# A transformer layer on eight cores: attention blocks in a new order, weight bounds on GpSimd, constants beside the x tiles, last tiles one by one

**Profile.** The page is one execution under the profiler, slowest core; times in us unless marked ns, Lnnn a source line. Parts: engine busy times, 40 slices in busy tenths (PEclk is TensorE's granted clock), DMA queues, the critical chain, the costliest instruction groups (busy, mean ns, idle before and its releaser), DMA issues. The chain is left out here.

```text
span 2696.8 us, 46170 instructions; the slowest of 8 cores (2685.0 to 2696.8 us)
## 1 busy us (share of the span) xinstructions
PE 2327.1 (86%) x14630; PEld 1043.1 (39%) x14630; DVE 1824.1 (68%) x2605; ACT 1776.2 (66%) x1812; POOL 611.1 (23%) x553
## 2 busy tenths in 40 slices
PE   4998888888775979999789899999987787999986
PEld 2443333333233434444334344444432343444432
DVE  4667777777587777887757355555546867777773
ACT  1198888888846755556221899999995676555531
POOL 1100001333355002243541000000003600232345
PEclk9999999999888989999999999999999898999998
DMA  7643333454633311121355100000012431111112
GB/s 158 111 140 130 123 126 127 147 143 139 198 117 126 118 48 55 63 76 66 96 162 105 26 14 16 17 17 17 17 48 79 141 133 47 56 63 71 64 62 78
DMA packets 76611, 238.81 MB, mean 89 GB/s; under 512 B 8032, under 2 KB 16352, under 8 KB 76128
## 3 DMA queue, kind: packets, MB, share of 16 engines
q0 software_dynamic: 41696, 126.36, 16.4%
q1 hardware_dynamic: 34688, 109.51, 11.9%
HBM read 210.94 MB, written 42.21 MB: 94 GB/s over the span
## 5 line engine op out<-in xcount | busy, mean ns | idle before, releaser
L760 ACT ACTIVATE s_pt<-psc,s_bnd 128x1024 bf16<-128x1024 f32 x1024 | 1065.0, 1120 | 137.1 <-PE psa L467 83.9
L467 PE MATMUL psa<-s_pt,s_vsb 64*128 64x512 bf16 (+1 forms) x4056 | 669.3, 387 | 63.5 <-DVE s_ivfm L665 62.0
L1171 PE MATMUL psc<-s_w2q,s_gact 128*128 128x512 fp8e4 x2048 | 457.9, 383 | 23.1 <-POOL s_gact L1427 14.0
L448 PE MATMUL psc<-s_qk 64*128 64x512 bf16 x2048 | 414.5, 385 | 62.9 <-ACT s_pt L760 53.7
L1382 ACT ACTIVATE s_gact<-s_hb,cb_sb,cw_sb 128x512 bf16<-128x512 bf16 x256 | 187.5, 803 | 304.7 <-DVE s_hb L1234 304.7
L387 PE MATMUL psb<-s_xn,s_xqfm 64*128 64x512 bf16 x1744 | 348.9, 379 | 12.0 <-DVE s_bnd L627 11.7
L1427 POOL CAST s_gact<-s_yi 128x1024 bf16<-128x1024 int16 x128 | 181.1, 1442 | 677.6 <-DVE s_yi L1298 677.5
L467 PEld LDWEIGHTS psa<-s_pt,s_vsb 64*128 64x128 bf16 (+1 forms) x4056 | 198.6, 100 | 289.9 <-issue 241.4
L1171 PEld LDWEIGHTS psc<-s_w2q,s_gact 128*128 128x128 bf16 x2048 | 201.7, 99 | 271.2 <-issue 36.8
L1136 PE MATMUL psa<-s_xqfm,s_w1g 128*128 128x512 bf16 x1024 | 244.5, 391 | 19.7 <-DVE s_sgb L1290 10.7
L590 DVE RECIPROCAL s_ivfm<-s_ivfm 128x512 f32<-128x512 f32 x64 | 214.2, 3346 | 41.7 <-DMA s_ivfm<-sums 41.7
(11 more groups left out here) (128 smaller groups left out, 2767.7 us busy)
## 6 DMA issues: line engine op xcount, KB each, us to landing
s_wst<-w_t POOLq DMA_DIRECT2D x64, 1024.0 KB, 6.0
s_w1g<-w1q SPq DMA_DIRECT2D x64, 512.0 KB, 3.2
s_wst<-x SPq DMA_DIRECT2D x32, 512.0 KB, 4.1
s_ivfm<-sums SPq DMA_DIRECT2D x128, 128.0 KB, 2.9
s_xb<-x SPq DMA_DIRECT2D x32, 512.0 KB, 3.9
x2scr<-s_xb SPq DMA_DIRECT2D x32, 512.0 KB, 2.6
s_x2b<-x2scr POOLq DMA_DIRECT2D x16, 1024.0 KB, 5.2
out<-s_x2b POOLq DMA_DIRECT2D x32, 512.0 KB, 3.8
```

The source lines that it names most:

```text
L448: ins = t_.matmul(scp[t % 2][:, h * 512:(h + 1) * 512], kbuf(p)[r, kt * 128:kt * 128 + 128], qbuf(p)[r, qb * 512:qb * 512 + 512], start=Tr ...
L467: ins = t_.matmul(acc[0:out, h * 512:(h + 1) * 512], vsb[rows, v1:v2], exps(t)[rows, h * 512:(h + 1) * 512], start=(kt == 0 and r == 0), s ...
L760: a.activation(exps(t), scp[t % 2][:], AF.Exp, bias=small(p, 13)).then_inc(ex)
L1171: ins = t.matmul(fps[:, f0:f0 + 512], gact[:, g0:g0 + 128], w2q[:, c * D + nb * 512:c * D + (nb + 1) * 512], start=(c == 0), stop=(c == HC ...
```

**Timings so far.**

| What | us |
|---|---|
| Time before, median of 3 runs | 2808.72 (2699.75 to 2936.07) |
| The profiled execution: its own time | 2698.32 |
| The profiled execution: span of the slowest core | 2696.8 |
| TensorE (PE) matmuls busy | 2327.1 (86%) |
| VectorE (DVE) busy | 1824.1 (68%) |
| ScalarE (ACT) busy | 1776.2 (66%) |
| GpSimd (POOL) busy | 611.1 (23%) |
| The exponentials (L760), 1024 of them | 1065.0 busy |

**Reference program.**

```python
# x: 16 sequences of 2048 x 1024; 16 heads of 64; hidden size 4096
x = x + _layernorm(attn(_layernorm(x), wq, bq, wk, bk, wv, bv, wo, bo))
x = x + _layernorm(ffn(_layernorm(x), w1, conv_w, conv_b, w2))
# attn: softmax(q k^T / sqrt(64)) v, heads joined, @ wo.T + bo
# ffn:  bit_linear(silu(depthwise_conv3(bit_linear(x, w1))), w2)
def bit_linear(x, w):        # forward values
    return einsum('bsd,hd->bsh', act_quant(x), weight_quant(w))
def act_quant(x):            # one scale for each row
    scale = 127.0 / clip(max(abs(x)), 1e-05)
    return clip(round(x * scale), -128, 127) / scale
def weight_quant(w):         # one scale for the whole matrix
    scale = 1.0 / clip(mean(abs(w)), 1e-05)
    return clip(round(w * scale), -1, 1) / scale
```

**Patch.** Attention: the projection rounds get other places within a block, the exponentials a fifth buffer, the accumulator is taken in one copy of 128 rows in place of two, and VectorE's list has a new order in which one weight unit follows the take. `to_ternary` writes integers bounded from above; the bound from below is a new GpSimd instruction in `store_f8`. Start: the constants are loaded in the same block as the x tiles, and the value weights in two halves. End: the last two tiles of the second sequence's FFN are done one after the other, the last tile's normalisation, sum and store in halves.

```diff
@@ _p0 (a block of its own ahead of all else) becomes class Constants @@
-        @blk.sync
-        def _(sp):
-            for a, b in [("eye16", "eye16"), ("eye32", "eye32"), ("bq_l", "bq"),
-                         ("bk_l", "bk"), ("cw_l", "cw"), ("cb_l", "cb")]:
-                sp.dma_start(sb[b][:], dr[a][:]).then_inc(cst, 16)
-            sp.wait_ge(cst, 96)
...
+    def load_eye(self, sp):
+        sp.dma_start(self.sb["eye16"][:], self.dr["eye16"][:]).then_inc(self.eye, 16)
...
@@ _attention @@
-    ROUNDS = [(0, 1), (1, 2), (3, 1), (4, 2), (6, 1), (7, 2), (9, 2), (11, 1), (12, 2), (14, 2)] + [(0, 0)] * 6
+    ROUNDS = {9: (0, 2), 10: (2, 2), 11: (4, 1), 12: (5, 2), 13: (7, 1), 14: (8, 2), 15: (10, 1),
+              0: (11, 1), 1: (12, 2), 2: (14, 1), 3: (15, 1)}
...
-        return pt[:, (t % 4) * 1024:(t % 4) * 1024 + 1024]
+        return pt[:, (t % 5) * 1024:(t % 5) * 1024 + 1024]
...
         def load_x(i):
             if i == 4:
-                sp.wait_ge(wv_in, 16)
+                if s == 0:
+                    consts.load(sp)
+                sp.wait_ge(wv_a, 16)
...
-        g.dma_start(wv.rearrange("p (dc he) -> p dc he", dc=DC),
-                    dr["wv_t"][:].rearrange("(dc p) he -> p dc he", p=128)
-                    ).then_inc(wv_in, 16)
+        for nb, done in enumerate((wv_a, wv_b)):
+            g.dma_start(wv.rearrange("p (dc he) -> p dc he", dc=DC)[:, :, nb * 512:(nb + 1) * 512],
+                        dr["wv_t"][:, nb * 512:(nb + 1) * 512].rearrange("(dc p) he -> p dc he", p=128)
+                        ).then_inc(done, 16)
...
         def store_f8(u):
-            g.wait_ge(w_int, 2 * u + 2)
+            g.wait_ge(w_int, u + 1)
             if u >= 2:
                 g.wait_ge(w_st[u % 2], 16 * (u // 2))
-            g.tensor_copy(final(u), wr8[:], saturate=False).then_inc(w_f8)
+            g.tensor_scalar_max(raw(u).bitcast(I32), raw(u).bitcast(I32), -1).then_inc(w_low)
+            g.wait_ge(w_low, u + 1)
+            g.tensor_copy(final(u), raw(u).bitcast(I32), saturate=False).then_inc(w_f8)
...
@@ take(b), on VectorE @@
-            for h in range(2):
-                v.wait_ge(av, 16 * b + 16)
-                rows = 128 if h else 65
-                v.tensor_copy(ivr[0:rows, h * 512:(h + 1) * 512],
-                              acc[0:rows, h * 512:(h + 1) * 512]).then_inc(taken)
+            v.wait_ge(av, 16 * b + 16)
+            v.tensor_copy(ivr[:, 0:1024], acc[:]).then_inc(taken)
...
         def to_ternary(u):
-            v.tensor_scalar(raw(k), raw(k), sb["swcol"][:, u // 16:u // 16 + 1], 1.0,
+            v.tensor_scalar(raw(k).bitcast(I32), raw(k), sb["swcol"][:, u // 16:u // 16 + 1], 1.0,
                             ALU.mult, ALU.min).then_inc(w_int)
-            v.wait_ge(w_int, 2 * u + 1)
-            if u >= 1:
-                v.wait_ge(w_f8, u)
-            v.tensor_scalar_max(wr8[:], raw(k), -1.0).then_inc(w_int)
...
@@ VectorE's list in the steps @@
             if t % 16 == 0 and t:
                 take(t // 16 - 1)
-            if t % 16 == 2 and p + 1 < NPAIR:
-                qk_evac(8 * (p + 1) + u // 16 * 2)
-                qk_evac(8 * (p + 1) + u // 16 * 2 + 1)
-            if t % 16 == 6 and p + 1 < NPAIR:
-                largest(8 * (p + 1) + u // 16 * 2)
-                largest(8 * (p + 1) + u // 16 * 2 + 1)
...
-            if t % 16 == 10 and t > 16:
-                invert(v, t // 16 - 1)
-                scale(v, t // 16 - 1)
-            if s == 0 and t < T:
...
-                if t % 16 in (7, 13):
-                    w = t // 16 * 2 + (t % 16 == 13)
-                    if t < T // 2:
-                        magnitude(w)
-                    else:
-                        to_ternary(w - 32)
+            k, nb = t % 16, u // 16
+            if s == 0 and k == 1 and t < T // 2:
+                magnitude(t // 16 * 2)
+            elif s == 0 and k == 1 and t > T // 2 + 16:
+                to_ternary(t // 16 * 2 - 32)
+            if k == 4 and p + 1 < NPAIR:
+                qk_evac(8 * (p + 1) + 2 * nb)
+                qk_evac(8 * (p + 1) + 2 * nb + 1)
+            if k == 7 and p + 1 < NPAIR:
+                largest(8 * (p + 1) + 2 * nb)
+                largest(8 * (p + 1) + 2 * nb + 1)
...
+            if k == 9 and t > 16:
+                invert(v, t // 16 - 1)
...
+            if k == 9 and t > 16:
                 scale(v, t // 16 - 1)
...
+            if s == 0 and k == 12 and t < T // 2:
+                magnitude(t // 16 * 2 + 1)
+            elif s == 0 and k == 12:
+                if t < T // 2 + 16:
+                    to_ternary(0)
+                to_ternary(t // 16 * 2 - 31)
...
@@ scalar(a): the exponentials @@
-            if t >= 4:
-                a.wait_ge(av, t - 3)
+            if t >= 5:
+                a.wait_ge(av, t - 4)
...
@@ _p5_ffn: TensorE, last pair of tiles of the second sequence @@
+            def last_pair():
+                for j in range(2):
+                    for kk in range(4):
+                        if j == 0:
+                            t.wait_ge(cst, 2 * (NW - 4 + kk) + 2)
+                        if j == 0 and kk == 0:
+                            t.wait_ge(cpd, NQ - 1)
+                        for c in range(8 * kk, 8 * kk + 8):
+                            g0 = c * 512 + 256 + j * 128
+                            for nb in range(2):
+                                f0 = j * D + nb * 512
+                                ins = t.matmul(fps[:, f0:f0 + 512], gact[:, g0:g0 + 128],
+                                               w2q[:, c * D + nb * 512:c * D + (nb + 1) * 512],
+                                               start=(c == 0), stop=(c == HC - 1))
+                    ins.then_inc(sl)
...
```

More of the change, by code:

```diff
@@ L108, in build_nc @@
     w1g = [ctx.place(s, "w1g", [128, 2 * 4096], F8) for s in range(SEQS)]
-    front = [Attention(ctx, s, xqfm[s], wo[s], attn[s], ivfm[s]) for s in range(SEQS)]
+    consts = Constants(ctx)
+    front = [Attention(ctx, s, xqfm[s], wo[s], attn[s], ivfm[s], consts) for s in range(SEQS)]
     middle = [Projection(ctx, s, attn[s], wo[s], xqfm[s], ivfm[s], w1g[s], front[s]) for s in range(SEQS)]
     with nc.Block() as blk:
-        first_half(blk, front[0], middle[0])
+        first_half(blk, consts, front[0], middle[0])
     _p5_ffn(ctx, 0, xqfm[0], ivfm[0], w1g[0], front[1], middle[1])
@@ L353, in gpsimd @@
                 load_w(j + 1)
-            if j % 8 == 6 and j < 62:
+            if j % 8 == 7 and j < 63:
                 bound_root(j // 8 + 1)
@@ L421, in weight_totals, with values @@
                       wsum[:, 32:34], start=True, stop=True).then_inc(w_tot)
-        def values(tt):
+        def values(tt, nb0=0, nb1=2):
             ps = scp[tt % 2]
@@ L430, in values @@
             for dc in range(DC):
-                for nb in range(2):
+                for nb in range(nb0, nb1):
                     ins = t_.matmul(ps[:, nb * 512:(nb + 1) * 512],
@@ L451, in scores, with v_weights @@
             ins.then_inc(sc)
+        def v_weights(t, h, rows):
+            v0 = (t % 16 * NPAIR + t // 64) * 129 + h
+            return vsb[rows, v0:v0 + 128]
         def attv_round(t, r):
-            p, kt = t // 64, t % 16
+            kt = t % 16
             if r == 0:
@@ L465, in attv_round @@
                 h = half ^ swapped
-                out, v1, v2 = (128, v0 + 1, v0 + 129) if h else (65, v0, v0 + 65)
-                ins = t_.matmul(acc[0:out, h * 512:(h + 1) * 512], vsb[rows, v1:v2],
+                ins = t_.matmul(acc[:, h * 512:(h + 1) * 512], v_weights(t, h, rows),
                                 exps(t)[rows, h * 512:(h + 1) * 512],
@@ L504, in tensor @@
             if i == 2:
-                t_.wait_ge(wv_in, 16)
-            if 2 <= i < NT + 2:
+                t_.wait_ge(wv_a, 16)
+                values(0, 0, 1)
+            elif i == 3:
+                values(1, 0, 1)
+                t_.wait_ge(wv_b, 16)
+                values(0, 1, 2)
+                values(1, 1, 2)
+            elif 2 <= i < NT + 2:
                 values(i - 2)
@@ L513, in tensor @@
         t_.wait_ge(sq_max, 8)
-        for dc in range(6):
+        for dc in range(5):
             for proj in range(2):
@@ L548, in tensor @@
                 attv_round(t, 0)
-            if n == 1 and k < 15:
+            if n and k in (2, 10, 11, 13):
                 project_round(d, r0)
@@ L567, in tensor @@
                 squares_round(t // 16 + 4, 1)
-            if s == 0 and t == T // 2 + 7:
+            if s == 0 and t == T // 2 + 8:
                 weight_totals()
@@ L703, in vector @@
                 offset(v, i + 2)
+            if s == 0 and i == 3:
+                v.wait_ge(consts.bias, 32)
+                v.wait_ge(consts.loaded, 80)
             if 3 <= i < NT + 3:
@@ L1002, in _ @@
     def _(g):
+        consts.fill(g)
         front.early_loads(g)
+        consts.load_biases(g)
+        g.wait_ge(consts.filled, 3)
         front.gpsimd(g)
```

(66 more changed lines are left out.)

108 lines of the change are left out of this document (56 added, 52 removed).

**Effect.** New time over old: 1.0149, so slower.

The changed kernel is slower by 1.5%: the ratio to the kernel before is 1.0149, 95% interval 1.011 to 1.0188. The profiled executions are 2698.32 us before and 2734.24 us after.

A forecast was written before the change was run, and what follows sets the result against it. The prediction took the first sequence's attention to be bound by a chain, ScalarE waiting for attention matmuls and those for VectorE's take, not by either engine's full rate. Sum: 2698 - 38 - 3 - 10 - 7 = 2640 us, range 2605 to 2685.

The forecast's parts named there:

- The first sequence, 38 us: First sequence's attention, roughly 500 steps: earlier take, less VectorE conversion work and a fifth buffer save 38 us.
- the prediction's own paces: Attention step times before the change: about 1.25 us in the first sequence, 1.085 us in the second.
- The second sequence, 3 us: Second sequence's attention, ScalarE 96% busy: 4% to give at most, counted as 3 us saved.
- The start, 10 us: Start of the kernel: x loads no longer behind the constants and value weights in halves save 10 us.
- The end, 7 us: After the last matmul: a last tile alone takes about 10 us, not 20; matmuls end 3 us later; saves 7 us.
- The opposite side: Slower case: new order stalls TensorE or ScalarE 1.5 us at each of 64 blocks, giving 2777 us; chance 0.06.

**Why the prediction was wrong.**

**Main cause.** The forecast was 2640 us and faster; the measured outcome is a ratio of 1.0149. What made the kernel slower is the weights' lower bound on GpSimd: with it alone moved back to VectorE, and all else of the change kept, the ratio to the kernel before is 0.9944. The instruction takes 5.40 us for 128x2048 integers. Two units need 18.8 us of GpSimd, which is all of a block (19.0 us with the bound on VectorE), a buffer's next load is issued behind it, and VectorE, which runs its list in order, stands in front of the late unit with the evacuation of q and k and the squares behind it. TensorE then waits for the squares and ScalarE for the scores. In the half of the first sequence's steps in which weights become ternary, VectorE waits 69.0 us for these loads, against 6.1 us with the bound on VectorE, and the half takes 346.0 us against 302.7 us (means of the eight cores). With every second load held back by a wait, the bound on VectorE and no extra GpSimd work, 35 of the 43 us came back.

VectorE's own instructions are stretched beside the bound as well. Its squares, output scaling and unit scaling take 122.9 us in that half, against 92.6 us with the bound on VectorE; the squares' mean on the slowest core is 1361 ns against 970 ns, and 424 ns in the kernel before. What this adds to the loss is not shown: extra GpSimd work that made hardly a unit late, 88.7 us of it, cost 4 us, but it lengthened VectorE's work by only 5.9 us. The Trainium skill, "GPSIMD Engine Reference", section "Engine selection", calls a one-input elementwise instruction on GpSimd "roughly line-rate"; the trace differs, with 5.40 us there and 1.27 us for VectorE's maximum of the same size (from float to integer). The Trainium skill, "SBUF — State Buffer", section "SBUF: two separate sides", says that the port pair which the two engines share is locked for a whole instruction; the stretched squares agree in kind, though one square began 0.07 us before a bound of 5.38 us and ended 1.4 us before it did.

**The step that failed.** The prediction gave the bound to GpSimd because GpSimd was "busy only 37 of 100 us". It priced neither the instruction (no row of the kernel before had an integer maximum on GpSimd) nor, what counts, the place of that work: it lies between a unit's scaling and the load that refills its buffer. Free time of an engine is not free time on a chain that passes through it. The nearest row was the cast of the same size, 1890 ns; the bound took almost three times that. The move was also to halve VectorE's conversion work; of the 39.5 us of maxima that it took off VectorE, 30.3 us came back as longer neighbours.

**The first sequence, 38 us forecast as a gain.** The change as it stands lost 40.9 us there (613.3 to 654.2 us), and with the bound on VectorE it gained 6.1 us (607.2 us), so the term was too large even without the bound. It also does not follow from the prediction's own paces: 1.25 and 1.085 us a step give some 82 us over 500 steps, not 45. The mechanism was partly right: in the stretch from 250 to 740 us the attention matmuls' wait for VectorE to take the finished block fell from 47.7 to 29.4 us, and ScalarE's wait for exponential buffers went away. In the half where weights become ternary the run with the bound on VectorE gained 14.5 us (317.2 to 302.7 us). The half where they are summed lost in every run as a mean of cores, 12.1 us in the changed kernel. Much of that goes with a collision. A unit right after the take frees its buffer there, so the 1 MB weight load is issued 1 to 3 us ahead of the transfer of the softmax sums; on the slowest core that transfer's median time to landing went from 2.9 to 6.0 us, and VectorE waited 31.3 us for it in the first half, against 0.7 us on the same core before. Core by core the half follows this wait. In the changed kernel and the five runs with its order in this half, the cores that waited 18.4 to 22.0 us took 290.1 to 299.6 us, about the 294.5 to 296.7 us of the kernel before, and those that waited 27 us or more took 307.3 to 318.1 us. No run removed the collision alone: with the units moved to later places (steps 8 and 13) VectorE did not wait for the transfer at all, but it waited 51.8 us (mean of cores) for TensorE's projection rounds, which kept their new places, against 20.5 us before, and that half took 314.3 us. So the collision is not shown as the whole cause.

**The second sequence, 3 us.** The right direction and too small: 15.2 us (553.0 to 537.8 us). The sum used "4% to give at most", about 22 us, and then counted a small part of it. Every run kept this gain, 537.7 to 538.2 us. ScalarE's waits for exponential buffers, 9.1 to 10.7 us on the cores before, are gone in the changed kernel, which is what a fifth buffer is for; which of the fifth buffer, the single copy and the new order of rounds brings the gain was not tried.

**The start, 10 us.** It came to nothing: the first exponential starts at 128.8 us before and after. The prediction looked at the x loads and the value weights only. Both biases had moved behind 4 MB of value weights and the first query and key weights on the same queue, and the program has VectorE wait for both ahead of the first value, which uses only one of them: it was evacuated at 46.30 us, after a wait of 11.57 us for the second bias. With only the bias loads put ahead of the weights the first exponential started at 120 to 126 us, 6.7 us earlier as a mean of cores, and the kernel took 2726.39 us in one execution, 8 us less than the changed one.

**The end, 7 us.** Right, in its parts too: from the last pair's first matmul to the end 40.5 us in place of 47.9 us, 7.4 us less. The last matmul now ends 9.7 us before the end in place of 20.1 us (10 forecast), and the pair's matmuls span 30.8 us in place of 27.8 us (3 us more forecast).

**The opposite side** was named (2777 us), by stalls of 1.5 us at every block, for instance through the reciprocal waiting for its transfer ahead of weight work. Stalls at the blocks did come. In the half where weights are summed they go with that very transfer, as above; in the half where weights become ternary, where 28.8 us over 16 blocks were lost, they came in the main through the weight load, which was not named.

**What to carry to other kernels.**

Before an instruction is given to an idle engine, find what waits behind its result: here 5.4 us between a buffer's last use and its next load made every unit late, and an engine that runs its list in order passed the wait on to work that has nothing to do with weights. If a load may come late, what uses it belongs behind the in-order list's other work for that block, not in front of it: here later places for the late units, with the bound left on GpSimd, took 19.2 us off the half in which weights become ternary. When constants are moved beside large loads, the first instruction that waits for each of them has to be looked up: here a bias load issued at 6.05 us behind the weights held the first value back until 46.30 us.

**What the runs showed of the hardware that was not expected.**

GpSimd's maximum of 128x2048 integers against a constant took 5.40 us as a mean (5.38 us in the timeline, 6.23 us at most); in four instructions of 128x512 it took 1.49 us each as a median and 1.6 to 1.7 us as a mean. GpSimd's cast of the same 128x2048 integers to fp8 took 1.89 us undisturbed, and VectorE's maximum from float to integer 1.23 us undisturbed. A VectorE square of 128x512 took up to 4.0 us beside the GpSimd bound, up to 1.8 us with GpSimd only casting and storing, and 0.42 us undisturbed. The 128 KB transfers of the sums took 4.8 to 6.1 us to land (medians, all cores, first half of the first sequence's steps) when a 1 MB load had been issued 1 to 3 us before, and 2.8 to 2.9 us in the kernel before, where the last such load had been issued some 5 us or more before. Twelve cores in four of the runs began their exponentials only at 140.7 to 143.8 us; their granted TensorE clock between 50 and 130 us was 0.80 to 0.83, while the other cores of these runs, at 0.93 to 0.97, began at 127.9 to 130.9 us.
